# An adaLN transformer block: the attention shift moved from h into the bias of q, k and v

**Trace summary.** How to read it: one execution, slowest core, us unless ns; L and a number is a source line. 1 busy time by engine, 2 the same in 40 slices (tenths; PEclk the granted TensorE clock), 3 DMA queues, 4 the chain that set the end, 5 groups by cost and what they waited for, 6 DMA issues and landing times. The chain is left out here.

```text
span 352.7 us, 8006 instructions; the slowest of 8 cores (348.1 to 352.7 us)
## 1 busy us (share of the span) xinstructions
PE 330.7 (94%) x2689; PEld 230.0 (65%) x2689; DVE 257.4 (73%) x529; ACT 256.6 (73%) x388; POOL 200.9 (57%) x326
## 2 busy tenths in 40 slices
PE   8878999799999999999999999999999999998893
PEld 7764543346355666667758775877776877997762
DVE  3824988868857594667749965997986998988560
ACT  8747999899999988967867877785757595343220
POOL 2032667333164618696798587968547967663630
PEclk9998999999999999999999999999999999999998
DMA  6988714326480240403712531002003000200001
GB/s 161 309 245 203 194 37 106 77 62 167 100 245 18 47 105 5 95 14 69 190 48 63 133 85 42 12 2 67 12 3 86 0 11 9 62 2 31 2 21 50
DMA packets 26177, 28.10 MB, mean 80 GB/s; under 512 B 8704, under 2 KB 17934, under 8 KB 26126
## 3 DMA queue, kind: packets, MB, share of 16 engines
q1 hardware_dynamic: 26126, 27.48, 30.3%
HBM read 10.30 MB, written 2.23 MB: 36 GB/s over the span
## 5 line engine op out<-in xcount | busy, mean ns | idle before, releaser
L1356 ACT ACTIVATE prob<-psS 128x1024 f32<-128x1024 f32 (+2 forms) x160 | 144.6, 947 | 20.1 <-PE psS L1917 16.3
L1161 POOL TENSOR_SCALAR_AFFINE_SELECT prob<-prob 128x128 f32<-128x128 f32 (+1 forms) x176 | 65.2, 401 | 42.9 <-ACT prob L1356 42.6
L1937 PE MATMUL psY<-prob,v_ones 128*17 128x256 f32 (+1 forms) x960 | 76.1, 425 | 1.7 <-POOL prob L1161 1.3
L1863 PE MATMUL psW<-wgu,xqT 128*128 128x352 f32 x384 | 70.4, 330 | 0.9 <-DVE dn_gated L1702 0.6
L1917 PE MATMUL psS<-qst,kst 64*128 64x256 f32 (+1 forms) x480 | 62.6, 354 | 6.1 <-ACT prob L1356 3.2
L1863 PEld LDWEIGHTS psW<-wgu,xqT 128*128 128x128 f32 x384 | 60.9, 188 | 6.5 <-issue 3.5
L1917 PEld LDWEIGHTS psS<-qst,kst 64*128 64x128 f32 x480 | 36.0, 185 | 43.4 <-ACT prob L1356 20.9
L1937 PEld LDWEIGHTS psY<-prob,v_ones 128*17 128x17 f32 x960 | 20.4, 96 | 34.4 <-issue 14.5
L1227 POOL TENSOR_TENSOR arena<-arena,h_scales 128x64 f32<-128x64 f32 (+1 forms) x30 | 27.7, 925 | 2.4
L884 DVE SCALAR_TENSOR_TENSOR arena<-arena,by_blocks 128x704 f32<-128x704 f32 (+1 forms) x30 | 27.4, 914 | 1.0
L1863 PE MATMUL psW<-wdown,hqT 128*128 128x256 f32 x204 | 26.5, 283 | 0.1
(11 more groups left out here) (149 smaller groups left out, 511.1 us busy)
## 6 DMA issues: line engine op xcount, KB each, us to landing
kst<-parts_k SPq DMA_DIRECT2D x48, 128.0 KB, 2.5
qst<-parts_q SPq DMA_DIRECT2D x48, 128.0 KB, 2.6
x_res<-x SPq DMA_DIRECT2D x8, 256.0 KB, 2.8
out<-x_res SPq DMA_DIRECT2D x8, 256.0 KB, 2.2
x_norm<-x SPq DMA_DIRECT2D x3, 512.0 KB, 5.6
y_all<-y_raw SPq DMA_DIRECT2D x48, 32.0 KB, 2.0
y_all<-w_mod SPq DMA_DIRECT2D x1, 1024.0 KB, 13.0
rows<-mod_dram SPq DMA_DIRECT2D x4, 256.0 KB, 4.3
```

The lines of the kernel that those rows point to most:

```text
L1161: ins = nc.gpsimd.affine_select(out=tile, in_=tile, compare_op=ALU.is_ge, fill=0.0, base=0, pattern=[[0, places], [1, P]], channel_multipl ...
L1356: nc.scalar.activation(weights(n, sg, g, kb, r), score_banks(n, sg, g, kb, r), ACT.Exp, scale=D ** -0.5).then_inc(exped, 1)
L1863: last = nc.tensor.matmul(out_ap, *((a, w) if weight_moves else (w, a)), start=(i == 0), stop=(i == len(todo) - 1))
L1937: last = nc.tensor.matmul(psY[j * M:j * M + D + 1, off:off + w], v_ones[:, kb, g * GH + j, :], weights(n, sg, g, kb, r)[:, t, i * w:(i + 1 ...
```

**Old kernel.**

- time, median of 3 (range): 354.59 us (354.5 to 356.8)
- the profiled execution's own time, and span of its slowest core: 354.5 us, 352.7 us
- spans of the 8 cores: 348.1 to 352.7 us
- busy: TensorE / its weight loads: 330.7 us (94%) / 230.0 us (65%)
- busy: VectorE / ScalarE / GpSimd: 257.4 / 256.6 / 200.9 us (73% / 73% / 57%)
- DMA: 28.10 MB, mean 80 GB/s

**Task.**

```python
mod = (_silu(L0_c) @ L0_wmod).reshape(L0_c.shape[0], 6, 1, -1)
sa, ca, ga, sb, cb, gb = (mod[:, 0], mod[:, 1], mod[:, 2], mod[:, 3], mod[:, 4], mod[:, 5])
ga = (2 * (ga >= 0) - 1) * jnp.maximum(jnp.abs(ga), 0.25)
gb = (2 * (gb >= 0) - 1) * jnp.maximum(jnp.abs(gb), 0.25)
h = _layernorm(x, axis=-1) * (1 + ca) + sa
# attention: qkv = h @ w_attn + b_attn, causal softmax of 16 heads of 16, y @ w_proj + b_proj
x = x + ga * _L0_attn_ref(h, L0_attn_w_attn, L0_attn_b_attn, L0_attn_w_proj, L0_attn_b_proj)
h = _layernorm(x, axis=-1) * (1 + cb) + sb
# ffn: FP4 quantize and dequantize of x and the weights, silu(gate) * up, 704 wide, then down
x = x + gb * _L0_ffn_ref(h, L0_ffn_w_gate, L0_ffn_w_up, L0_ffn_w_down)
```

**Patch.** The shift (sa) no longer enters h. Its product with w_attn is made once for both sequences, in fp32 from the raw weights (attn_shift), and added to the bias of q, k and v, which now differs by sequence (attn_bias). ScalarE writes the high part of h straight from the bank with the scale alone, and VectorE makes the low part from the bank too, which therefore stays held until VectorE has read it. The load of w_down waits for the product as well, since it goes where the raw weights were. All five lists of stages are new (the first lines of three are shown); z is the new stage.

```diff
     "pe": (
-        "TTkkkqqVrVqqkssmssTssvTrvvvssqssVqssvrvssVvssvwsvsrvsswvwwsvssvsvrssvsvswsqssvssvvsqTssvTswwsvvr"
...
+        "kzTTzkqqVrVkqkssqssmTssvvTrssvvqssVqssvrvssVsvsvwsvsvrssvsvswsvsrvsswvsvswsqssvvsvqwTssvswTssvws"
...
     "dve": (
-        "aNmiTTIaqqrqqcTMTrWcqrWcWqcyrywWcwWwanrwcwWqqyycTTwWwcrqnWwqwyawwrptwlxqXptFQqlrgyugxusguTgXTouQ"
...
+        "amNizTzTIqaqrqqcMTTWrcqrWcrqWcyWwycwraWcwnqwWqywcTwyrTWwqcwWnwqaywwwrptlxFXqpqtrQlgTxugyusgTXoug"
...
     "sp": (
-        "ooLssrsswrssssosryyrsseyesrysssSeerasyornsslslsysdrseleysrsryeerysstslsyraryseeysnrsyeetrslyreye"
...
+        "ooLssrsssssrsyorssrysesSwyreyssesrsesayolsnllsrsersyresydsseyesryrtlsssrysryassreyeesetylrnyryre"
...
+    for i in range(2):
+        add('pe', 0, 'attn_shift', (i,), [('dve', 0, 'mod_cols'), ('sp', 0, 'load_x', 0)] if i == 0 else [
+            ('dve', 0, 'attn_bias', 0)])
+        add('dve', 0, 'attn_bias', (i,), [('pe', 0, 'attn_shift', i)])
...
-            add('pe', b, 'h_T', (cc, hf), [('act', b, 'ln1', hf), ('dve', b, 'ln1', hf)] + know(*ago), bank_until=('act', b, 'h_T', cc, hf))
-            add('act', b, 'h_T', (cc, hf), [('pe', b, 'h_T', cc, hf), ('dve', 0, 'mod_cols')] + know(*ago,
-                last_h_T('dve', cc, b, hf)))
+            add('pe', b, 'h_T', (cc, hf), [('act', b, 'ln1', hf), ('dve', b, 'ln1', hf)] + know(*ago), bank_until=('dve', b, 'h_T', cc, hf))
+            add('act', b, 'h_T', (cc, hf), [('pe', b, 'h_T', cc, hf), ('dve', 0, 'mod_cols')] + know(*ago))
...
-        qk_bias = bias_cols[:, 1, 0:2 * CC].rearrange("p (ten u) -> p ten u", u=CC)
-        v_bias = bias_cols[:, 0, 2 * CC:3 * CC]
+        qk_bias = sb("qk_bias", [2, CC, B])
...
+        shift_rows = hq_odd[0:3 * ROW_GROUP, 2:4, :]
+        shift_wide = hq_odd[:, 0, CC * ROW_GROUP:2 * CC * ROW_GROUP].rearrange("p (k m) -> p k m", k=CC)
+        v_bias_wide = hq_odd[:, 4, 0:CC * ROW_GROUP].rearrange("p (k m) -> p k m", k=CC)
...
+        ps_shift_rows = psS[:, 0, 0:C]
+        ps_shift_cols = psS[:, 1, 0:CC * 3 * ROW_GROUP].rearrange("p (c g r) -> p g c r", c=CC, g=3)
...
+                sp.wait_ge(shift_made, 1)
...
                 act.wait_ge(cols_made, 2)
-                at_least(act, h_lo, (i - 1) * CC + cc + 1)
-                nc.scalar.activation(h_full[:, cc, :], bank(n, "h_T", cc, hf), ACT.Identity,
-                                     bias=mod_cols[:, 0, cc, n % B:n % B + 1],
-                                     scale=mod_cols[:, 1, cc, n % B:n % B + 1]).then_inc(bank_read(n, "h_T", cc, hf), 1)
                 if i:
                     wait_last(act, (i - 1) // NH, front_uses((i - 1) % NH))
-                wait_bank(act, read, n, ("h_T", cc, hf))
-                nc.scalar.activation(hT[0][:, cc, :], h_full[:, cc, :], ACT.Copy).then_inc(h_hi, 1)
+                nc.scalar.activation(hT[0][:, cc, :], bank(n, "h_T", cc, hf), ACT.Identity,
+                                     scale=mod_cols[:, cc, n % B:n % B + 1]).then_inc(h_hi, 1)
 
             def qk(n, u, ten, hf):
                 wait_bank(act, written, n, ("qk", u, ten, hf))
-                act.wait_ge(bias_made, 2)
+                act.wait_ge(attn_biased, 3)
...
-                                     bias=qk_bias[:, ten, u:u + 1]).then_inc(qk_hi, 1)
+                                     bias=qk_bias[:, ten, u, n % B:n % B + 1]).then_inc(qk_hi, 1)
...
-                nc.vector.tensor_copy(mod_cols[:, 0, :, :], ps_cols[:, 0, :, :]).then_inc(cols_made, 1)
-                nc.vector.tensor_scalar(mod_cols[:, 1, :, :], ps_cols[:, 1, :, :], 1.0, None, ALU.add
+                nc.vector.tensor_copy(shift_wide.rearrange("p k (r b) -> p k r b", b=B),
+                                      ps_cols[:, 0, :, :].unsqueeze(2).to_broadcast([P, CC, ROW_GROUP // B, B])
+                                      ).then_inc(cols_made, 1)
+                nc.vector.tensor_scalar(mod_cols[:, :, :], ps_cols[:, 1, :, :], 1.0, None, ALU.add
...
+            def attn_bias(n, i):
+                dve.wait_ge(shift_made, i + 1)
+                if i == 0:
+                    nc.vector.tensor_copy(shift_rows.rearrange("p i q -> p (i q)"), ps_shift_rows[0:3 * ROW_GROUP, :]
+                                          ).then_inc(attn_biased, 1)
+                    return
+                dve.wait_ge(bias_made, 2)
+                nc.vector.tensor_tensor(qk_bias[:, :, :, :], bias_cols[:, 1, 0:2 * CC].rearrange(
+                                            "p (ten u) -> p ten u", u=CC).unsqueeze(3).to_broadcast([P, 2, CC, B]),
+                                        ps_shift_cols[:, 0:2, :, 0:B], ALU.add).then_inc(attn_biased, 1)
+                nc.vector.tensor_tensor(
+                    v_bias_wide.rearrange("p k (r b) -> p k r b", b=B),
+                    bias_cols[:, 0, 2 * CC:3 * CC].unsqueeze(2).unsqueeze(3).to_broadcast([P, CC, ROW_GROUP // B, B]),
+                    ps_shift_cols[:, 2, :, 0:B].unsqueeze(2).to_broadcast([P, CC, ROW_GROUP // B, B]), ALU.add
+                    ).then_inc(attn_biased, 1)
...
-                nc.vector.tensor_tensor(hT[1][:, cc, :], h_full[:, cc, :], hT[0][:, cc, :].bitcast(F32), ALU.subtract
-                                        ).then_inc(h_lo, 1)
+                nc.vector.scalar_tensor_tensor(out=hT[1][:, cc, :], in0=bank(n, "h_T", cc, hf),
+                                               scalar=mod_cols[:, cc, n % B:n % B + 1],
+                                               in1=hT[0][:, cc, :].bitcast(F32), op0=ALU.mult, op1=ALU.subtract
+                                               ).then_inc(bank_read(n, "h_T", cc, hf), 1)
...
+            def attn_shift(n, i):
+                if i:
+                    pe.wait_ge(attn_biased, 1)
+                    for cc in range(CC):
+                        last = nc.tensor.transpose(psS[:, 1, cc * 3 * ROW_GROUP:(cc + 1) * 3 * ROW_GROUP],
+                                                   shift_rows[:, cc, :], ident[0:3 * ROW_GROUP, 0:3 * ROW_GROUP])
+                    last.then_inc(shift_made, 1)
+                    return
+                pe.wait_ge(loaded["wattn"], 16)
+                pe.wait_ge(cols_made, 1)
+                for ck in range(CC):
+                    for group in range(3):
+                        w = raw_attn[:, ck, group * C:(group + 1) * C]
+                        out = ps_shift_rows[group * ROW_GROUP:(group + 1) * ROW_GROUP, :]
+                        if group < 2:
+                            w = w.rearrange("p (y m d) -> p y d m", m=NM, d=D)
+                            out = out.rearrange("p (y d m) -> p y d m", m=NM, d=D)
+                        last = nc.tensor.matmul(out, shift_wide[:, ck, :], w, start=(ck == 0), stop=(ck == CC - 1))
+                last.then_inc(shift_made, 1)
...
-                        pe.wait_ge(h_lo, i + CC)
+                        wait_bank(pe, read, n, *(("h_T", cc, hf) for cc in range(CC)))
...
-                    last = nc.tensor.matmul(ps_late[0:ROW_GROUP, 1, :], v_bias[:, ck:ck + 1].to_broadcast([P, ROW_GROUP]),
+                    last = nc.tensor.matmul(ps_late[0:ROW_GROUP, 1, :], v_bias_wide[:, ck, :],
```

More of the change, by code:

```diff
@@ L66 @@
-        "ddhhd"),
+        "kzTTzkqqVrVkqkssqssmTssvvTrssvvqssVqssvrvssVsvsvwsvsvrssvsvswsvsrvsswvsvswsqssvvsvqwTssvswTssvws"
+        "rsvqssvvVsswVssvvvsswqsvsswwwssvrvsspssvvqpsvssvsqssvvssxTvssrgussvvvgussgTssugVssvvussvvssVxhss"
+        "vvrssvvhgqssdhssvrvssuhpgssvvdqussvvrssgussvvgqqssvrvssuxssvvphhssvrgussvvvgdssvussvvvhhgrssvvds"
+        "svvvssugrssvvvussvvvsshxphvvrvssgugussvvvssrdhhssvvvgussvdssvvhgussvvvxhrpssvvgugussvvdhhssvvvss"
+        "dgvrvvssugussvvvsshxvvssphgruvvvssgduhssvhgssvvvussvguvvvxdhkhgugupkdhhkgugudhkhxdguguhhgugukckk"
@@ L67 @@
+        "hhddhhd"),
     "act": (
[L68 to L71, removed]
+        "nTTqqrVfnVssqqssvssrTbTvvssysqsvbVssrqssbVsyvswssrbsssysswsbrssswssyqsswbnswqsssTsswsrTbswqsysvv"
@@ L72 @@
+        "ssbwssVVvsswsqsswssrwwssnsylssqssxsqsssXslssrTgssgvssgTxasysgssVssssaVhssXrsshgyvssqhssrshvsgsys"
+        "lvqssxrssvgagyssqsqsrssXssyvhhsslgarsgyvsvsssshhagxrsysssssrgssyssshsaXrhgssgyssssahrhlysssgsxsh"
+        "sgsXsrhasygsgsslahhsssxsygrssgssshsaXssgrhlgsysxsshhgassssgyXahhggahhlggxhhXagghhagghhahh"),
     "dve": (
-        "aNmiTTIaqqrqqcTMTrWcqrWcWqcyrywWcwWwanrwcwWqqyycTTwWwcrqnWwqwyawwrptwlxqXptFQqlrgyugxusguTgXTouQ"
-        "nhrshgyroydunqphthqldxrgyuXgusoqgrqQupthshgyourlgxyudrshhoXygrndunguspQhrhoygugtyushdlrohgxuXdgn"
@@ L75 @@
-        "husrQhopgtguyuslxdhyoyrhgnduXgusQohrptghyulgxudsXhgyhoungusQdhyhounusptodhhluxuXDdsQedouusouusoH"
-        "fdddR"),
+        "amNizTzTIqaqrqqcMTTWrcqrWcrqWcyWwycwraWcwnqwWqywcTwyrTWwqcwWnwqaywwwrptlxFXqpqtrQlgTxugyusgTXoug"
+        "usrnohQhyygqdrhnuphtdglxuqXrsgugyrqoquQpthshguylorgxudyshhronyXgdrgunushyprQhtygougusrdohlhxgdyX"
+        "uhgusrQhonpgtguusldhhxrodXygnugushoQprtyghulygxdusXhnghougyusdQyhohnuusptodhhluxuXDdsQedouusoufu"
+        "soHdddR"),
     "pool": (
```

(37 more changed lines are left out.)

**Forecast.** Bounds: the head's chain of small steps until the first scores, then full ScalarE, and full TensorE from 100 us. Terms: h 0, head -1.3, ScalarE -1.7, other reorderings 0, making -3.0, or 351.6 us, range 348.3 to 356.0.

**Outcome.** Run time went up by 2.0%.

| | before | after |
|---|---|---|
| time | 353.3 to 356.8 us | 360.6 to 362.65 us |
| ratio to before | | 1.0197, 95% interval 1.0142 to 1.0252 |
| the profiled execution: own time, span of its slowest core | 354.5, 352.7 us | 360.6, 358.9 us |
| median span of the eight cores | 349.8 us | 357.7 us |
| busy: TensorE, ScalarE, VectorE | 330.7, 256.6, 257.4 us | 332.3, 252.7, 258.6 us |

The account below looks back on a forecast made before the run.

Parts of the forecast that it names:

- The head gains 1.3 us: Head, up to the first scores: k's low part ahead of the statistics and w_down's load behind the early stacks, -1.3 us.
- The shift's product: Head, ahead of h's transposes: six added 256-column products and two transposes, 0.8 us, about what two dropped copies give back.
- ScalarE's six later passes are worth 1.7 us: From 30 to 150 us: six dropped copies, 3.8 us; only 2.5 us ahead of 100 meet idle TensorE, giving -1.7 us.
- The bank is held longer: At h: VectorE's low part now reads the bank, which is held longer; no size given.
- The other reorderings are 0 on balance: Remaining changes of stage order, beyond the head's named moves: 0 us on balance.
- The strongest way to the other side: Head's extra link delays first qk eviction, stacks land later, TensorE waits after 150 us: 357 us; over 1% slower 0.14.

**Why the prediction was wrong.**

The forecast was 351.6 us, 3 us under the kernel before; measured was a ratio of 1.0197, some 7 us over it. **The main cause is the new order of the stages, and not the shift's product.** The new lists with the old computation took 362.4 to 364.9 us (ratio 1.0247). The largest single piece is one stop near 110 us in every core: moving one load of 256 KB (the second layernorm's scale and shift rows) to its place ahead of a wait gave back some 3 us. The ratio fell from 1.0197 to 1.0117, with intervals that just touch (1.0142 to 1.0252 and 1.0078 to 1.0157), and TensorE's idle time between 100 and 145 us fell from 3.2 to 0.8 us.

- *The head gains 1.3 us, by k's low part moving ahead of the statistics and by w_down's load moving behind the early stacks.* It gained 0.3 us: as a median of the eight cores the first scores start at 26.06 us instead of 26.38. The gain of 1.65 us that the two slowest cores show (25.91 against 27.56) is luck of the cores, which lie up to 2.9 us apart. The shift's product was put at 0.8 us, set against two dropped copies. That size came from sixteen matmul records of 1.27 us taken for sixteen products; they are eight, two records each, so six products scale to 0.95 us, with the transposes on top. The products took 1.29 us and the transposes 0.38, they waited for w_attn's load, and the first qk product moved by 1.7 us (14.03 to 15.69, medians). k's low part did move ahead of the statistics and gained 0.8 us (18.94 to 18.11), but q's came 1.3 us later. The load of w_down could give nothing here: the kernel before issued it at 25.9 to 27.1 us, behind the early stacks already.
- *ScalarE's six later passes are worth 1.7 us, since TensorE idles ahead of 100 us.* ScalarE did shed 3.9 us in all (256.6 to 252.7). In the new lists the computation was worth more than forecast at first: against the old computation in the same lists the 57th exponential starts 3.3 us earlier (106.97 against 110.22 us), but 3.5 us of lead are there by the 10th, so it doesn't come from the passes behind that one. Of the lead 1.0 us is left at the last exponential. The step was right in its direction, as far as this shows; its size was not confirmed, as the ratios of the two (1.0197 and 1.0247) can't be told apart.
- *The bank is held longer.* This was named and priced at nothing. That is the step that failed for the computation. In the old lists, with one pair of splits of h moved on VectorE, it made TensorE wait 2.52 and 3.30 us for VectorE's reading of h's bank, and the kernel took 363.6 to 366.4 us. So the old lists do not suit it, and no run here has the computation in lists where the kernel falls below the kernel before.
- *The other reorderings are 0 on balance.* This is the step that failed for the result. Zero was put there without a reason. Five lists were new over their whole length, and TensorE had no slack from 100 us on (49.76 of 50 us busy between 100 and 150 us), so that a wait there goes into the time. Two things came. First, SyncE's list put the load of rows and two stacks behind a load that waits for the last weight transpose. When it was free at 96.9 us, the load of rows went out at 99.25 and landed after 8.6 us, k's stack behind it landed 6 to 8 us after its issue, ScalarE waited 4.07 us, and TensorE stood for 4.19 us (all in the slowest core). Then TensorE's clock fell: the granted clock was 0.50 (1.2 GHz) from 115 to 120 us, where it had been 1.00 ahead of the stop. The same happened in all eight cores, behind stops of 1.73 us and more. The Trainium skill, "TensorE: Matmul & The Clock Gate", Part 1, says that throttled is the default and that activity releases it; this trace agrees, with half clock behind 4.19 us of idleness. Second, from 145 to 220 us TensorE idles 2.7 us in short pieces against 0.4 (means of the cores), and 2.4 us with the new lists and the old computation.
- *The strongest way to the other side* was 357 us, by late first stacks and waits after 150 us. The first stacks were not late: their first twelve transfers were in at 28.62 us in both kernels (medians). The waits after 145 us came, for 2.3 us more idle time, but the stop at 110 us was not in it, and the measured time lay above the range's upper end of 356.0 us.

That the late stack came from the load of rows, and not from the volume in front of it, rests on two runs. With one load of x_res instead of two between the load of rows and the stack, the stack still took 7.1 us to land in the slowest core, a stop came at a wait of GpSimd for x_res, and the time was 363.8 to 365.7 us. With the load of rows early, and all three loads of x_res ahead of the stack, it landed in 3.0 to 4.4 us by core, and the stop was gone. The Trainium skill, "DMA: Bandwidth & Descriptors", section "Queues, rings and completion order", says that SyncE has one ring on each of the 16 DMA engines and that each engine consumes descriptors in ring order. That a slow transfer then delays what is issued behind it is a conclusion of this document; it fits landings of 6.0 to 7.5 us behind the load of rows and 3.0 to 4.4 without it. Still, the load is not enough by itself. When it was moved to the late place in the kernel before, the stack took about as long to land (5.1 to 8.9 us for its last transfer, against 6.5 to 7.9), and the time stayed at 353.5 and 354.4 us. There the last transfer was issued at 99.3 us instead of 104.1, so it was in at 107.6 instead of 111.0 us, about when ScalarE asked for it (107.3; in the changed kernel 108.0; medians of the cores). So both were needed, the slow load ahead of the stack and the late issue of the stack. The late issue comes from waits that stand ahead in SyncE's list. With the load of x_res moved behind q's stack, SyncE waited for that stack instead, for 3.5 us in the slowest core, and the load of rows still went out at 96.9 us, against 99.3 with the change and 89.7 before it (medians); so it is the place behind either wait that is late, and not the load of x_res alone.

What is left after the early load, 4.2 us over the kernel before (ratio 1.0117), is settled in part. With the old lists beyond 145 us the ratio was 1.0069, and the idle time from 160 to 220 us fell from 2.3 to 0.4 us, so about 2 us belong to the new tail. But a wait of 1.7 us came up at the seam, and the two ratios' intervals overlap. The rest, some 2 us, was not isolated.

**What to carry to other kernels.**

When a change comes with a new order of stages, price the order by itself. Where the fullest engine is 99% busy, look in each in-order list for an issue that waits long, and for what stands behind it: everything there goes out late and in one burst. Compare medians of all cores when two kernels are set side by side by a single event, since the slowest core is another one each time. And when a pass over a PSUM bank is dropped, ask who frees the bank now, and which stage takes it next.

**What the runs showed of the hardware.**

The load of rows (scale and shift of the second layernorm) reads two rows of 256 values from DRAM into all 128 partitions, 256 KB. It took 4.7 to 9.4 us to land in every trace read, wherever in the list it stood. The load of the gates, as large and as often repeated but one row of 512 values, took 3.2 to 5.6 us, and the last load of x_res, of the same size, in pieces of 256 values and not repeated, 2.5 to 2.9 us. The rate falls while it is under way: stretches of the slowest core of after, the last two columns being the DMA engines' busy share and GB/s.

```profile
98.00:101.00 3.00, 3.00 (x22) 1.69 (x15) 2.08 (x8) 2.90 (x6) 2.31 (x3) 1.00 0.82 233
101.00:104.00 3.00, 3.00 (x27) 1.67 (x26) 1.93 (x7) 3.00 (x6) 1.70 (x6) 1.00 0.59 81
104.00:107.00 3.00, 3.00 (x17) 2.02 (x19) 0.00 (x0) 3.00 (x6) 0.77 (x2) 1.00 0.82 178
```

Between 101 and 104 us the engines are 0.59 busy at 81 GB/s, with two loads of x_res issued and k's stack on its way out. Whether it is the repeated reading in small pieces that makes it slow was not tried; one row of 512 values in its place would be the thing to try.
